# Scaling query and key rows by their inverse norm after the rotation instead of before it

### What is the reference?

```python
DEPTH, HEADS, DIM_HEAD, WINDOW, QK_SCALE = 6, 16, 64, 32, 8.0
def l2norm(t):
    return t / jnp.maximum(jnp.linalg.norm(t, axis=-1, keepdims=True), 1e-12)
def rotate_half(x):
    x1, x2 = jnp.split(x, 2, -1)
    return jnp.concatenate([-x2, x1], -1)
def attn_layer(x, Wqkv, qs, ksc, Wo):
    q, k, v = jnp.split(x @ Wqkv, 3, -1)             # then split into 16 heads
    q = l2norm(q) * qs
    k = l2norm(k) * ksc
    freqs, scale = rotary_tables(n)
    cos, sin = jnp.cos(freqs), jnp.sin(freqs)
    q = q * cos * scale + rotate_half(q) * sin * scale
    k = k * cos / scale + rotate_half(k) * sin / scale
    out = local_attention(q, k, v)                   # windows of 32, softmax
    return out @ Wo
for i in range(DEPTH):
    x = attn_layer(shift_tokens(x), Wqkv[i], q_scale[i], k_scale[i], Wo[i]) + x
    x = ffn_layer(shift_tokens(x), ln_g[i], ln_b[i], W1[i], b1[i], W2[i], b2[i]) + x
```

### What was edited?

Query and key rows are rotated without having been scaled: DVE multiplies the swapped halves by the sine table (`rotated`), POOL the rows by the cosine table (`own_rows`), DVE adds both (`rope_sum_rows`), and a last multiplication on DVE by the inverse norm writes a new buffer `ready` (`scaled`), which PE transposes. The power -1/2 is one instruction for query and key together, over 32 columns in place of 16, once per group. The order on DVE is new: both rotary sums and both scalings stand at the end of the step, behind the row sums and their reciprocals; before, the query's rotary sum stood ahead of them between the maximum and the sums. In step s = 2 POOL waits with `own_rows` until DVE has written the feed-forward part's normalised rows.

```diff
-            def root(g, s, j):
-                pool.wait_ge(ssq_out, 2 * g + j + 1)
-                hold(PARTS + 2 * s + j)
-                pool.tensor_scalar(ssq_floor[:, j], ssq[:, j], NORM_FLOOR, None, ALU.max).then_inc(floor_out, 1)
-                pool.wait_ge(floor_out, 2 * g + j + 1)
-                pool.tensor_tensor(rnorm[:, s % 2, j], ssq_floor[:, j], minus_half[:], ALU.pow).then_inc(rnorm_out, 1)
-            def unrotated(it, s, j):
-                pool.wait_ge(unit_out, 2 * (it * NT + s) + j + 1)
-                pool.wait_ge(turned_out, 2 * (it * NT + s) + j + 1)
+            def root(g, s):
+                pool.wait_ge(ssq_out, 2 * g + 2)
+                hold(PARTS + s)
+                pool.tensor_scalar(ssq_floor[:, s % 2], ssq[:, s % 2], NORM_FLOOR, None, ALU.max).then_inc(floor_out, 1)
+                pool.wait_ge(floor_out, g + 1)
+                pool.tensor_tensor(rnorm[:, s % 2], ssq_floor[:, s % 2], minus_half[:], ALU.pow).then_inc(rnorm_out, 1)
+            def own_rows(it, s, j):
+                g = it * NT + s
+                if j == 0:
+                    pool.wait_ge(sq_out, 2 * g + 2)
+                    pool.wait_ge(turned_out, 2 * g + 2)
                 row = table[:, bass.ds(it // BATCH, 1), 2 * j, s, :].rearrange("p o d -> p (o d)")
                 pool.tensor_tensor(qk_rows(s, j), qk_rows(s, j), heads(row, H), ALU.mult).then_inc(own_out, 1)
...
-                    for j in range(2):
-                        if s == 1 and next_layer is not None:
-                            for c in ((0,), (1, 2))[j]:
-                                low_weights(next_layer, c)
-                        if not (last and s >= NT - 2):
-                            root(g + 2, s, j)
+                    if s == 1 and next_layer is not None:
+                        for c in range(3):
+                            low_weights(next_layer, c)
                     if s == 1 and next_layer is not None:
                         low_weights(next_layer, 3)
+                    if not (last and s >= NT - 2):
+                        root(g + 2, s)
                     divide(g)
...
-            def unit_rows(g, s, j):
-                dve.wait_ge(rnorm_out, 2 * g + j + 1)
-                dve.wait_ge(raw_out, 2 * (2 * g + j + 1))
-                dve.tensor_tensor(qk_rows(s, j), qk_rows(s, j), each(rnorm[:, s % 2, j], DH), ALU.mult).then_inc(unit_out, 1)
...
+            def rope_sum_rows(g, s, j):
                 dve.wait_ge(own_out, 2 * g + j + 1)
-                dve.wait_ge(turned_out, 2 * g + j + 1)
-                dve.tensor_tensor(turned[:, j], turned[:, j], qk_rows(s, j), ALU.add).then_inc(rotary_out, 1)
+                dve.tensor_tensor(turned[:, j], turned[:, j], qk_rows(s, j), ALU.add).then_inc(rope_out, 1)
+            def scaled(g, s, j):
+                dve.wait_ge(rope_out, 2 * g + j + 1)
+                dve.wait_ge(rnorm_out, g + 1)
+                if not isinstance(g, int) or g:
+                    dve.wait_ge(k_turn if j else q_turn, 2 * g)
+                dve.tensor_tensor(ready[:, j], turned[:, j], each(rnorm[:, s % 2, j * H:(j + 1) * H], DH), ALU.mult).then_inc(rotary_out, 1)
...
                     if ahead:
-                        unit_rows(g + 1, ns, 0)
-                        rotated(nit, ns, 0)
-                        unit_rows(g + 1, ns, 1)
+                        for j in range(2):
+                            rotated(nit, ns, j)
                     if s == 2 and not first:
                         ffn_normed(f)
-                    if ahead:
-                        rotated(nit, ns, 1)
                     if ahead2:
-                        norms(g + 2, 0)
+                        norms(g + 2, s, 0)
...
-                    softmax_top(g)
-                    if ahead:
-                        rotary_sum(g + 1, ns, 0)
+                    for j in range(2):
+                        top(g, j)
+                    for j in range(2):
+                        below_top(g, j)
+                    if ahead2:
+                        norms(g + 2, s, 1)
                     if s == 3 and not first:
                         ffn_product(f, 1)
                         ffn_product(f, 2)
-                    if ahead2:
-                        norms(g + 2, 1)
-                    if ahead:
-                        rotary_sum(g + 1, ns, 1)
-                    row_sums(g)
+                    for j in range(2):
+                        row_sum(g, j)
+                    for j in range(2):
+                        row_inverse(g, j)
+                    if ahead:
+                        for j in range(2):
+                            rope_sum_rows(g + 1, ns, j)
+                            scaled(g + 1, ns, j)
...
-                        ins = pe.transpose(turn_ps[:, j, m * P:(m + 1) * P], turned[:, c, pair, :].rearrange("p h d -> p (h d)"), ident[:])
+                        ins = pe.transpose(turn_ps[:, j, m * P:(m + 1) * P], ready[:, c, pair, :].rearrange("p h d -> p (h d)"), ident[:])
```

More of the change, by code:

```diff
@@ L104, in build @@
         causal_mask = sb("causal_mask", [P, 2, P], BF16)
-        minus_half = sb("minus_half", [P, H])
+        minus_half = sb("minus_half", [P, 2 * H])
         stats = sb("stats", [P, NT, 6])
@@ L138, in build @@
         squares = sb("squares", [P, 2, H, DH])
-        ssq = sb("ssq", [P, 2, H])
-        ssq_floor = sb("ssq_floor", [P, 2, H])
-        rnorm = sb("rnorm", [P, 2, 2, H])
+        ssq = sb("ssq", [P, 2, 2 * H])
+        ssq_floor = sb("ssq_floor", [P, 2, 2 * H])
+        rnorm = sb("rnorm", [P, 2, 2 * H])
         unit = sb("unit", [P, 4, H, DH])
         turned = sb("turned", [P, 2, H, DH])
+        ready = sb("ready", [P, 2, H, DH])
         q_diag = sb("q_diag", [P, PAIRS, 4, 2 * WIN])
@@ L237, in build @@
         x_copied, xT_ps, shift_out = sem("x_copied"), sem("xT_ps"), sem("shift_out")
-        qkv_ps, sq_out, ssq_out, floor_out, rnorm_out, unit_out = (
-            sem(n) for n in ("qkv_ps", "sq_out", "ssq_out", "floor_out", "rnorm_out", "unit_out"))
-        raw_out, own_out, turned_out, rotary_out = sem("raw_out"), sem("own_out"), sem("turned_out"), sem("rotary_out")
+        qkv_ps, sq_out, ssq_out, floor_out, rnorm_out = (sem(n) for n in ("qkv_ps", "sq_out", "ssq_out", "floor_out", "rnorm_out"))
+        raw_out, own_out, turned_out, rope_out, rotary_out = (
+            sem(n) for n in ("raw_out", "own_out", "turned_out", "rope_out", "rotary_out"))
         q_turn, k_turn, p_turn, q_out, k_out, p_out = (sem(n) for n in ("q_turn", "k_turn", "p_turn", "q_out", "k_out", "p_out"))
@@ L571, in sequence @@
                         copy_rows(it + 1)
-                    if not (last and s == NT - 1):
+                    ahead = not (last and s == NT - 1)
+                    if ahead:
+                        if s == 2 and not first:
+                            pool.wait_ge(f_normed, NT * it)
                         for j in range(2):
-                            unrotated(it + (s + 1) // NT, (s + 1) % NT, j)
-                    for j in range(2):
-                        if s == 1 and next_layer is not None:
-                            for c in ((0,), (1, 2))[j]:
-                                low_weights(next_layer, c)
-                        if not (last and s >= NT - 2):
-                            root(g + 2, s, j)
+                            own_rows(it + (s + 1) // NT, (s + 1) % NT, j)
+                    if s == 1 and next_layer is not None:
+                        for c in range(3):
+                            low_weights(next_layer, c)
                     if s == 1 and next_layer is not None:
                         low_weights(next_layer, 3)
+                    if not (last and s >= NT - 2):
+                        root(g + 2, s)
                     divide(g)
@@ L594, in _ @@
             for j in range(2):
[L595 to L599, removed]
+                own_rows(0, 0, j)
+            for s in range(2):
+                root(s, s)
             sequence(0, first=True)
@@ L830, in _, with norms @@
                     low_rows(0)
-            def norms(g, j):
+            def norms(g, s, j):
                 dve.wait_ge(sq_out, 2 * g + j + 1)
-                if not isinstance(g, int) or g:
-                    dve.wait_ge(rnorm_out, 2 * g - 2 + j + 1)
-                dve.tensor_reduce(ssq[:, j], squares[:, j], AX.X, ALU.add).then_inc(ssq_out, 1)
-            def unit_rows(g, s, j):
-                dve.wait_ge(rnorm_out, 2 * g + j + 1)
-                dve.wait_ge(raw_out, 2 * (2 * g + j + 1))
-                dve.tensor_tensor(qk_rows(s, j), qk_rows(s, j), each(rnorm[:, s % 2, j], DH), ALU.mult).then_inc(unit_out, 1)
+                if not isinstance(g, int) or g >= 2:
+                    dve.wait_ge(rnorm_out, g - 1)
+                dve.tensor_reduce(ssq[:, s % 2, j * H:(j + 1) * H], squares[:, j], AX.X, ALU.add).then_inc(ssq_out, 1)
             def rotated(it, s, j):
                 g = it * NT + s
```

(37 more changed lines are left out.)

### Where does the old version spend its time?

One profiled execution on the slowest core, in us unless ns is written; L12 is line 12 of the kernel. 1 busy time (PEld: TensorE's weight loads), 2 busy tenths in 40 slices (PEclk: granted clock), 3 DMA queues, 4 the chain that ended last, 5 costly groups with the idle time before them and its releaser, 6 DMA issues.

```text
span 2232.9 us, 57004 instructions
## 1 busy us (share of the span) xinstructions
PE 1923.5 (86%) x21376; PEld 1471.9 (66%) x21376; DVE 1898.8 (85%) x2825; ACT 1608.5 (72%) x2775; POOL 1811.3 (81%) x1275
## 2 busy tenths in 40 slices
PE   5899876989898998889888989988898989899883
PEld 3455435767676777577666767776776767677762
DVE  6778648889889989899898899898998988998963
ACT  4667656778777777777787777777777877777760
POOL 3633229999999898989999998989899999989861
PEclk7999978999999999999999999998999999999986
DMA  2000011011101111111011011111110110111110
GB/s 74 2 3 1 25 32 36 23 29 39 53 26 41 43 30 53 35 40 34 28 37 55 26 41 43 28 55 35 40 34 28 34 58 26 40 42 27 33 35 24
DMA packets 56471, 77.44 MB, mean 35 GB/s; under 512 B 30184, under 2 KB 38440, under 8 KB 56360
## 3 DMA queue, kind: packets, MB, share of 16 engines
q1 hardware_dynamic: 56360, 76.26, 11.9%
HBM read 20.47 MB, written 2.10 MB: 10 GB/s over the span
## 4 chain that ended last, share of the span: by engine, by line
PE 33%; DVE 26%; issue 19%; ACT 10%; POOL 10%; DVEq 1%; SPq 0%; DMA 0%; ACTq 0%; POOLq 0%
PE ffn_ps L1519 7%; DVE ssq L838 4%; DVE rowmax L867 4%; DVE turned L860 4%; PE ffn_ps L1552 3%; DVE unit L844 3%; PE score_ps L1503 3%; POOL rnorm L546 2%; PE turn_ps L1458 2%; PE proj_ps L1442 2%; ACT unit L1102 2%; PE proj_ps L1444 2%; PE proj_ps L1443 2%; DVE gelu L895 2%; PE ffn_ps L1331 2%
## 5 line engine op out<-in xcount | busy, mean ns | idle before, releaser
L546 POOL TENSOR_TENSOR rnorm<-ssq_floor,minus_half 128x16 f32<-128x16 f32 x192 | 571.2, 2975 | 16.0
L553 POOL TENSOR_TENSOR unit<-unit,table 128x1024 f32<-128x1024 f32 x192 | 491.3, 2569 | 95.0 <-DVE turned L854 95.0
L1102 ACT ACTIVATE unit<-proj_ps 128x512 f32<-128x512 f32 x384 | 219.4, 600 | 210.4 <-PE proj_ps L1444 194.5
L854 DVE TENSOR_TENSOR turned<-unit,table 128x1024 f32<-128x1024 f32 x192 | 296.7, 1545 | 69.0 <-PE turn_ps L1458 47.1
L844 DVE TENSOR_TENSOR unit<-unit,rnorm 128x1024 f32<-128x1024 f32 x192 | 312.3, 1626 | 23.1 <-POOL rnorm L546 23.0
L559 POOL TENSOR_TENSOR probs<-probs,rrow 128x512 f32<-128x512 f32 x192 | 305.9, 1613 | 13.7 <-DVE rrow L879 13.7
L1442 PE MATMUL proj_ps<-wqkv_hi,shift_lo 128*128 128x512 f32 x576 | 273.9, 476 | 33.0 <-POOL wqkv_lo L518 26.5
L860 DVE TENSOR_TENSOR turned<-turned,unit 128x1024 f32<-128x1024 f32 x192 | 269.3, 1403 | 0.0
L1458 PE MATMUL turn_ps<-ident,turned 128*128 128x128 f32 x1536 | 218.8, 282 | 45.2 <-DVE turned L860 17.4
L1458 PEld LDWEIGHTS turn_ps<-ident,turned 128*128 128x128 f32 x1536 | 179.6, 144 | 100.5 <-DVE turned L860 37.1
L1142 ACT ACTIVATE probsT<-turn_ps 64x512 f32<-64x512 f32 x384 | 227.7, 593 | 19.7 <-PE turn_ps L1468 14.6
(11 more groups left out here) (144 smaller groups left out, 4214.8 us busy)
## 6 DMA issues: line engine op xcount, KB each, us to landing
v_odd<-v_even SPq DMA_DIRECT2D x96, 384.0 KB, 3.5
v_odd<-v_even SPq DMA_DIRECT2D x72, 128.0 KB, 3.4
gelu<-in_wqkv SPq DMA_DIRECT2D x14, 256.0 KB, 3.4
wo_s<-in_wo SPq DMA_DIRECT2D x6, 512.0 KB, 3.3
gelu<-in_wqkv SPq DMA_DIRECT2D x6, 512.0 KB, 3.8
f_shift<-xmid SPq DMA_DIRECT2D x24, 128.0 KB
f_shift<-xmid SPq DMA_DIRECT2D x24, 127.0 KB
w_s<-in_w SPq DMA_DIRECT2D x6, 384.0 KB, 4.0
```

Source lines behind the costliest of these rows:

```text
L546: pool.tensor_tensor(rnorm[:, s % 2, j], ssq_floor[:, j], minus_half[:], ALU.pow).then_inc(rnorm_out, 1)
L553: pool.tensor_tensor(qk_rows(s, j), qk_rows(s, j), heads(row, H), ALU.mult).then_inc(own_out, 1)
L854: dve.tensor_tensor(turned[:, j].rearrange("p h (s d) -> p h s d", s=2), odd_half(qk_rows(s, j), H), row.broadcast_to([P, H, 2, WIN]), ALU ...
```

### How long did it take before?

| | before |
|---|---|
| span of the profiled execution, which is its own time | 2232.9 us |
| busy: PE, DVE, ACT, POOL | 86%, 85%, 72%, 81% |
| chain that ended last: PE, DVE, ACT, POOL, issue | 33%, 26%, 10%, 10%, 19% |
| one group, steady state (window 500 to 2200 us, 176 divisions on POOL, two per group) | 19.3 us |
| ACT, query out of PSUM (`take_q`), one of four per group | 0.590 us |
| PE, transposes of query or key rows, eight | 0.87 to 1.03 us at 2.4 GHz |
| PE, scores of half a group, 32 small matmuls | 1.15 us |
| DVE, sum of squares (L838), one of two per group | 1.208 us |
| DVE, rotary sum (L860), one of two per group | 1.403 us |

### What happened to the run time?

New time over old: 1.0168, so slower.

The changed kernel takes 2271.6 us (median of 4 runs, 2267.2 to 2276.9), the kernel before 2233.5 us beside it (4 runs). The ratio is 1.0168, 95% interval 1.0141 to 1.0194: slower by 38 us. The profiled execution has a span of 2275.1 us.

A forecast was written before the change was run, and what follows sets the result against it. No single engine was taken to bound the kernel: POOL and DVE, each about nine tenths busy, were tied in a loop through PE and ACT. -1.2 - 0.7 + 1.0 = -0.9 us per group, times 96, gave 2146 us, range 2075 to 2225.

The forecast's parts named there:

- Four of the eight large DVE operations at about 1.2 us: DVE's scalings and sums, beside POOL's power: 2 x 0.4 and 2 x 0.2, 1.2 us per group saved.
- were to run mostly beside reductions: POOL's work beside DVE's table products, which took 1.55 us before: mostly reductions in the new order.
- POOL saves 1 to 2 us per group: POOL loses a mark (0.70 us), a floor and one of two powers; its slack isn't added to DVE's sum.
- the estimated 4.6: POOL's one power over 32 columns: 4.6 us against 5.9 for two, at 103 ns a column; at worst no saving.
- 0.7 us per group of DVE's waits for the transposes and the power go: DVE's waits for q_turn and k_turn (46.5 us in 88 groups) and for the power (14.6) vanish.
- The query leaves DVE later: Rotated query ready only at step's end: the maximum's wait for the scores, 23.4 us, grows about 1 us per group.
- 7.5 us were counted: From rotated query to scores, through transposes and copies: about 7.5 us, against some 6.5 us of DVE work meanwhile.
- The form of the sum: Per group -1.2 - 0.7 + 1.0 = -0.9 us, times 96: -86 us.
- The way to a slower kernel: Loop of scores, maximum, sums, rotation, transposes idles 2.5 us or more every group: about 2290 us; chance of slower 0.18.

### Why was the prediction wrong?

The forecast was 2146 us, 86 us faster; the kernel became 38 us slower.

**The main cause.** The change made DVE's and POOL's work cheaper, but its new orders put two pieces of work where PE waits for them. First, the two rotary sums and the two scalings now all stand at the end of DVE's step, and behind them, in step s=3 of each iteration, the feed-forward store. PE stood 2.5 us idle for that store, ahead of the output projection, with the key's transposes and the next scores behind it; the kernel before had no idle time there (0.0 against 49.3 us in the window from 500 to 2200 us). With the store moved ahead of the key's sum and scaling alone, the changed kernel went from 2271.6 to 2214.9 us. Second, in the step that prepares the next layer's weights, POOL does the power behind the last piece of weights, ahead of the division, after it has waited 7.0 us for that piece, and PE stands 4.6 us for the division. With the power moved ahead of the piece alone, the kernel took 2237.3 us. The other way round, the kernel before with all weights ahead of both its powers took 18 us more (2253.3 us). With both moves it took 2178.6 us, 2.4% faster than the kernel before in the same comparison. So these two placements, 93 us together, turn a gain of about 55 us into the measured loss of 38.

That gain is itself a balance. An iteration has four steps, s=0 to 3, each counted from the start of a group's first subtraction to that of the next group. The step from s=1 became 3.4 us shorter in every iteration without weights, some 58 us in all, and the steps from s=0 and s=2 became 1.3 us longer each, some 63 us in all; with both moves the step from s=3 is 1.4 us shorter than before (20.5 against 21.9) and the weight step 4.9 us (21.9 against 26.8).

**Point by point.**

- *Four of the eight large DVE operations at about 1.2 us, 1.2 us per group saved.* The four came to 1.32 and 1.20 us on average, as meant. But the table products, which were to run mostly beside reductions, went from 1.55 to 1.75 us, since POOL's divisions, held behind the power, now run beside both of them (in the step from s=2 the divisions ran from 1347.24 to 1350.27 us and the two products, 4.06 us together, from 1347.29). Of the 1.2 us, 2 x (0.30 + 0.20 - 0.21) = 0.6 us were left. The forecast had read what runs beside the products in the old order only. This contention is not what made the kernel slower: with the query's sum and scaling ahead of the row sums the products took 1.39 us on average, and the kernel took 2287.1 us.
- *POOL saves 1 to 2 us per group, which was not added to the sum.* POOL's busy time fell by 241 us, 2.5 us per group. The power of 32 columns took 5.46 us, not the estimated 4.6. The estimate started from the mean of the 4-column power, 1722 ns, but 17 of its 23 instances began beside a DVE multiplication and took 1.9 to 2.0 us, the other six 1.00 to 1.02. By 2.96 us for 16 and 5.46 for 32 columns I estimate 0.156 us a column and 0.46 us fixed, so merging two saves only the fixed part.
- *0.7 us per group of DVE's waits for the transposes and the power go.* They nearly did: in the window from 500 to 2200 us 46.5 us became none and 14.6 became 5.9.
- *The query leaves DVE later, which adds about 1.0 us of wait for the scores per group.* This step failed, in size and in what it counted. DVE's wait for the squares grew from 3.4 to 175.8 us and that for the scores from 23.4 to 46.1, together (172.4 + 22.7) / 87 = 2.2 us per group. PE, which before hardly waited for the rotated rows (3.2 us from 500 to 2200 us), now stood 141.5 us for the scaled ones. Part of DVE's growth was the store: with the store alone moved ahead of the key's pair, the two waits were 92.0 and 59.5 us, 1.4 us per group more than before. From the ready query to the scores 7.5 us were counted; in the timeline of the step from s=2 the query was ready at 1344.98 us and the last maximum, which waited for the scores, started at 1355.13, 10.2 us later. The forecast's count had left out, among other things, the second half of the scores (1.4 us).
- *The form of the sum.* Savings and the new wait were added as if independent. But what DVE saves ahead of an instruction that waits for the scores only lengthens that wait: DVE was busy 96 us less (1898.8 to 1802.9), and the kernel was slower. And the sum had one price for all groups, while the two dearest items sit in single steps: the store (2.7 us in the step from s=3) and the weight step (5.7 us). Neither the feed-forward store nor the weights were in it at all. The diff shows the power going behind the last weights; that the sums and scalings now stand ahead of the store shows only in the whole kernel.
- *The other side.* The way to a slower kernel was named, a new loop that idles in every group, priced at 2290 us. The time came near that, but by another way. DVE did idle, and the lateness of the query was shown to cost 1.3 us in the step from s=0 (18.3 to 17.0 us when the query's sum and scaling stood ahead of the row sums). That kernel took 2287.1 us nonetheless, since the same two operations then held up POOL's power and with it the division. What it costs in the step from s=2 stays open. The store and the weights decided.

One thing went better than forecast, and no term of the sum had it: the step from s=1 fell by 3.4 us. In it, POOL now waits with its products until DVE has written the feed-forward part's normalised rows, and these went from 822 to 337 ns a row tile, 1.9 us for the four of an iteration. This was read from the traces and not tried alone, and it leaves 1.5 of the 3.4 us unassigned.

The Trainium skill, "SBUF — State Buffer", section "Who interferes with whom", says that a DVE instruction with two SBUF inputs contends with a GpSimd instruction that reads SBUF, while a reduction never contends. The trace agrees: the mark, a tiny multiplication ahead of each power, took 0.20 us beside reductions and 1.19 us when it started under a DVE sum. The section "SBUF: two separate sides" of the same page of the Trainium skill says that whoever starts first holds the shared ports for the whole instruction and the other fully blocks. The mark fits that, as it ended with the sum. DVE beside POOL's power does not: in the changed kernel, 500 to 2200 us, 141 rotary sums and 81 scalings ran wholly inside a power of 5.46 us and took at most 1.22 and 1.23 us, where the shortest anywhere took 1.17 and 1.22. Here the measurement decides: the power did not hold DVE up.

### What carries over to other kernels?

When work is moved within an in-order engine, list what stands behind it, and price what those later instructions release on other engines; here the small store (0.68 us) at the end was worth 57 us. Work that is needed late belongs into a hole that the engine has anyway, ahead of the wait, and not between that wait and something that others wait for. Read the rare steps by themselves: an average over all groups had neither of the two causes in it.

### What did the runs show of the hardware that was not expected?

- A tiny GpSimd instruction can cost six times its length by where it starts: the 128x1 mark took 0.20 us beside DVE reductions, and 1.19 us when a DVE sum of two SBUF inputs had begun 0.26 us earlier; it ended at 1343.70, that sum at 1343.64. The power behind it took 6.23 us instead of 5.46, having begun 0.36 us after a scaling of 1.27 us. A DVE sum or scaling that begins inside a power is not held up (222 of them, at most 1.23 us).
- GpSimd's power is nearly linear in columns, down to a small fixed part: 1.00 us (shortest) at 4, 2.93 at 16 and 5.46 at 32 columns.
